# Second FFN product with the GELU blocks as weights: result in token layout, no spread and no transposed eviction

**Trace summary.** The page is one execution under the profiler, slowest core; times in us unless marked ns, Lnnn a source line. Parts: engine busy times, 40 slices in busy tenths (PEclk is TensorE's granted clock), DMA queues, the critical chain, the costliest instruction groups (busy, mean ns, idle before and its releaser), DMA issues.

```text
span 216.2 us, 4299 instructions
## 1 busy us (share of the span) xinstructions
PE 208.2 (96%) x1453; PEld 170.0 (79%) x1453; DVE 132.5 (61%) x468; ACT 122.2 (57%) x208; POOL 4.5 (2%) x27
## 2 busy tenths in 40 slices
PE   7999999989899999999999999999999999999990
PEld 3899999964469879779779689689699599576750
DVE  1454433435364768868868868858958732877642
ACT  2454334336674386495595594594682896386420
POOL 2000000012200000000000000000000000000000
PEclk9999999999999999999999999999999999999999
DMA  6463530000000000000000000000000000023335
GB/s 151 90 155 66 122 64 0 0 0 0 3 3 0 0 3 0 5 0 0 0 0 0 0 0 0 0 0 0 0 0 0 3 2 0 0 77 113 99 112 171
DMA packets 14868, 6.69 MB, mean 31 GB/s; under 512 B 7912, under 2 KB 14792, under 8 KB 14856
## 3 DMA queue, kind: packets, MB, share of 16 engines
q1 hardware_dynamic: 14568, 6.27, 11.1%
q10 hardware_dynamic: 288, 0.27, 0.4%
HBM read 3.48 MB, written 3.06 MB: 30 GB/s over the span
## 4 chain that ended last, share of the span: by engine, by line
PE 95%; DVE 1%; issue 1%; ACT 1%; DVEq 0%; ACTq 0%
PE bank L493 30%; PE bank L363 15%; PE bank L476 8%; PE bank L477 7%; PE bank L478 7%; PE bank L525 5%; PE bank L316 4%; PE bank L573 3%; PE bank L512 3%; PE bank L513 3%; PE bank L439 2%; PE bank L448 2%; PE bank L333 1%; PE bank L338 1%; PE bank L456 1%
## 5 line engine op out<-in xcount | busy, mean ns | idle before, releaser
L493 PE MATMUL bank<-z,e 128*128 128x129 f32 (+1 forms) x576 | 69.3, 276 | 0.0
L493 PEld LDWEIGHTS bank<-z,e 128*128 128x128 f32 (+1 forms) x576 | 67.3, 190 | 0.9
L676 ACT ACTIVATE e<-bank,shift_c 128x746 f32<-128x746 f32 x48 | 42.3, 882 | 25.4 <-PE bank L478 23.9
L477 PE MATMUL bank<-zt_lo,zt_hi 128*128 128x373 f16 x96 | 30.8, 321 | 0.1
L478 PE MATMUL bank<-zt_hi,zt_lo 128*128 128x373 f16 x96 | 30.8, 321 | 0.0
L476 PE MATMUL bank<-zt_hi 128*128 128x373 f16 x94 | 30.4, 324 | 0.2
L722 ACT ACTIVATE g<-bank,fc_bias 128x374 f32<-128x374 f32 x32 | 15.7, 574 | 11.0 <-PE bank L513 11.0
L637 ACT ACTIVATE y<-bank,bias_c 128x373 f32 (+1 forms) x16 | 9.1, 572 | 20.0 <-PE bank L363 20.0
L795 DVE BATCH_NORM_STATS2 bn<-y (+1 forms) x16 | 8.8, 548 | 17.9 <-ACT y L637 17.9
L690 ACT ACTIVATE n<-h,ln_off,ln_rstd 128x128 f32<-128x128 f32 x48 | 19.3, 487 | 0.0
L929 DVE TENSOR_SCALAR z<-h,ln_mean,ln_rstd 128x128 f32<-128x128 f32 x42 | 11.4, 343 | 10.4 <-ACT h L668 10.4
(11 more groups left out here) (137 smaller groups left out, 295.0 us busy)
## 6 DMA issues: line engine op xcount, KB each, us to landing
out<-r SPq DMA_DIRECT2D x8, 256.0 KB
xin<-in_x SPq DMA_DIRECT2D x8, 160.0 KB
out<-r SPq DMA_DIRECT2D x8, 117.0 KB
xin<-in_x SPq DMA_DIRECT2D x8, 74.4 KB
xin<-in_x SPq DMA_DIRECT2D x16, 32.0 KB
fc_rows<-in_L_ffn_fc_w SPq DMA_DIRECT2D x1, 256.0 KB, 3.2
xin<-in_x SPq DMA_DIRECT2D x8, 29.2 KB
wpad<-in_L_tok_W ACTq DMA_DIRECT2D x1, 200.0 KB, 3.3
```

The lines of the kernel that those rows point to most:

```text
L477: nc.tensor.matmul(dst, zt_hi[:, at:at + P], zt_lo[:, cols], start=False, stop=False)
L493: last = nc.tensor.matmul(o_ps[:, par, j * (C + 1):(j + 1) * (C + 1)], e[0:rows, k, tile_cols(i):tile_cols(i) + P], z[zu][0:rows, k, :], s ...
L676: nc.scalar.activation(e[:, i, 0:T].rearrange("p (a n) -> p a n", a=2), s_ps[:, i % 2, :, 0:NP], ACT.Exp, bias=shift_c[:, :]).then_inc(e_o ...
```

**Old kernel.**

| what | value |
|---|---|
| median of 3 runs | 218.06 us (217.8 to 218.76) |
| profiled execution, its own time | 219.49 us |
| span in the trace | 216.2 us |
| granted TensorE clock, mean | 0.998 |
| PE busy (matmul) | 208.2 us, 96% |
| PEld busy (weight load) | 170.0 us, 79% |
| DVE busy | 132.5 us, 61% |
| ACT busy | 122.2 us, 57% |
| chain that ended last, by engine | PE 95%, DVE 1%, issue 1%, ACT 1% |

**Task.**

```python
h = _L0_tok_ref(x, W, b, gamma, beta)          # x (8, 750, 80) -> h (8, 746, 128): 5-tap context product, relu, batch norm
h = h + _L0_attn_ref(_layernorm(h, axis=-1))   # softmax(z z^T) z over 746 tokens, per batch
h = h + _L0_ffn_ref(_layernorm(h, axis=-1), fc1_w, fc1_b, fc2_w, fc2_b)

def _L0_ffn_ref(x, fc1_w, fc1_b, fc2_w, fc2_b):
    ll, lh, hl, hh = _haar_dwt2(x)             # ll (8, 373, 64)
    ll_up = _interp_linear_last(ll, c)         # 64 -> 128
    h = jax.nn.gelu(jnp.einsum('bfc,hc->bfh', ll_up, fc1_w) + fc1_b, approximate=False)   # hidden 512
    ll_new = jnp.einsum('bfh,oh->bfo', h, fc2_w) + fc2_b
    return _haar_idwt2(ll_new, lh, hl, hh)     # only ll changes: each of four outputs gets 0.5 * (ll_new - ll)
```

**Change tried.**

`project` now takes blocks of `g` (128 hidden units x 128 pairs) as weights and streams fc2 (64 columns): three blocks times four hidden groups are twelve fp32 products per batch, and the result has pairs on partitions. `spread`, its constant and `u_sb` are gone. fc2 is scaled by 0.5 when it is evicted. A new VectorE operation in `band` forms 0.5 * (bias - ll) in token layout for each batch; `band_change` adds it to the product and doubles the columns, and `finish` adds to `r` from SBUF. The last batch is finished and stored block by block. `g` is padded to 384 columns.

```diff
-        g = [sb(f"g{u}", [P, KC, NPE]) for u in range(2)]
-        u_sb = [sb(f"u_sb{u}", [P, NB * P]) for u in range(2)]
+        g = [sb(f"g{u}", [P, KC, NB * P]) for u in range(2)]
+        less_ll = sb("less_ll", [P, B, NB, CH])
+        change = [sb(f"change{u}", [P, NB, C]) for u in range(2)]
...
-        u_ps = bank67
-        d_ps = bank45
+        d_ps = bank67[:, :, 0:NB * CH].rearrange("p u (j c) -> p u j c", c=CH)
+        d_last_ps = bank03[:, 0:NB, 0:CH]
...
-            sp.wait_ge(o_ok, B)
-            store_blocks(B - 1)
-            sp.wait_ge(o_ok, B + 1)
+            for j in range(NB - 1):
+                sp.wait_ge(o_ok, B + j)
+                sp.dma_start(out_v[B - 1, P * j:P * j + P, :],
+                             r[:, B - 1, j, :, :].rearrange("p t c -> p (t c)")).then_inc(out_done, 16)
+            sp.wait_ge(o_ok, B + NB - 1)
             store_rest(B - 1)
...
             def project(b, u):
-                if isinstance(b, int) and b < 2:
+                if b < 2:
                     pe.wait_ge(ll_t_ok, B)
                 else:
-                    pe.wait_ge(u_ok, b - 1)
-                for k in range(KC):
-                    pe.wait_ge(g_ok, KC * b + k + 1)
-                    rows = slice(CH * (k % 2), CH * (k % 2) + CH)
-                    last = nc.tensor.matmul(u_ps[rows, u, 0:NPE], fc2_t[:, k, :], g[u][:, k, :],
-                                            start=(k < 2), stop=(k >= KC - 2))
-                last.then_inc(u_mm, 1)
+                    pe.wait_ge(change_ok, b - 1)
+                pe.wait_ge(g_ok, KC * b + KC)
+                for j in range(NB):
+                    dst = d_last_ps[:, j, :] if b == B - 1 else d_ps[:, u, j, :]
+                    for k in range(KC):
+                        last = nc.tensor.matmul(dst, g[u][:, k, P * j:P * j + P], fc2_t[:, k, :],
+                                                start=(k == 0), stop=(k == KC - 1))
+                    if b == B - 1:
+                        last.then_inc(d_last_mm, 1)
+                if b < B - 1:
+                    last.then_inc(d_mm, 1)
...
-            def spread(b, u):
-                pe.wait_ge(u_ok, b + 1)
-                if isinstance(b, int) and b == 0:
-                    pe.wait_ge(h2_ok, 2 * B)
-                elif b > 1:
-                    pe.wait_ge(o_ok, b - 1)
-                for j in range(NB):
-                    last = nc.tensor.matmul(d_ps[:, u, C * j:C * j + C], u_sb[u][:, P * j:P * j + P], dup,
-                                            start=True, stop=True)
-                last.then_inc(d_mm, 1)
...
+                dve.wait_ge(half_bias_ok, 1)
+                bias = fc2_bias[:, :].unsqueeze(1).broadcast_to((P, NB, CH))
+                nc.vector.scalar_tensor_tensor(less_ll[:, b, :, :], ll2[:, :, :], -0.25, bias, ALU.mult, ALU.add)\
+                  .then_inc(less_ok, 1)
...
             def band_change(b, u):
-                nc.vector.scalar_tensor_tensor(u_sb[u][:, 0:NPE], u_ps[:, u, 0:NPE], fc2_bias[:, :],
-                                               ll_t[:, b, :].bitcast(FP32), ALU.add, ALU.subtract)\
-                  .then_inc(u_ok, 1)
+                cv = change[u][:, :, :].rearrange("p j (c two) -> p j c two", two=2)
+                dv = d_ps[:, u, :, :].unsqueeze(3).broadcast_to(cv.shape)
+                lv = less_ll[:, b, :, :].unsqueeze(3).broadcast_to(cv.shape)
+                nc.vector.tensor_tensor(cv, dv, lv, ALU.add).then_inc(change_ok, 1)
...
+            def finish_last(b, u):
...
+                for j in range(NB):
+                    dve.wait_ge(d_last_mm, j + 1)
...
+                    nc.vector.tensor_tensor(cv, dv, lv, ALU.add).then_inc(change_ok, 1)
+                    dve.wait_ge(change_ok, b + j + 1)
+                    rv = r[:, b, j, :, :]
+                    nc.vector.tensor_tensor(rv, change[u][:, j, :].unsqueeze(1).broadcast_to(rv.shape), rv, ALU.add)\
+                      .then_inc(o_ok, 1)
```

More of the change, by code:

```diff
@@ L65, in tower_kernel @@
         warm = sb("warm", [P, 512], FP16)
-        cst = sb("cst", [P, 2 * P])
-        interp2, dup = cst[:, 0:P], cst[:, P:2 * P]
+        interp2 = sb("interp2", [P, P])[:, :]
         ident = sb("ident", [P, P])[:, :]
@@ L76, in tower_kernel @@
         fc2_rows = sb("fc2_rows", [CH, HID])
-        fc2_bias = sb("fc2_bias", [P, 1])
+        fc2_bias = sb("fc2_bias", [P, CH])
         shift_c = sb("shift_c", [P, 1])
@@ L126, in tower_kernel @@
         r = sb("r", [P, B, NB, 2, C])
-        g = [sb(f"g{u}", [P, KC, NPE]) for u in range(2)]
-        u_sb = [sb(f"u_sb{u}", [P, NB * P]) for u in range(2)]
-        fc1_raw = g[0][:, 1:3, :].rearrange("p k n -> p (k n)")[:, 0:HID]
+        g = [sb(f"g{u}", [P, KC, NB * P]) for u in range(2)]
+        less_ll = sb("less_ll", [P, B, NB, CH])
+        change = [sb(f"change{u}", [P, NB, C]) for u in range(2)]
+        fc1_raw = sb("fc1_raw", [P, HID])[:, :]
         bank03 = ps("bank03", [P, 4, 512])
@@ L201, in tower_kernel @@
         q_ok, ll2_ok, ll_hi_ok, ll_lo_ok = sem("q_ok"), sem("ll2_ok"), sem("ll_hi_ok"), sem("ll_lo_ok")
+        less_ok, half_bias_ok = sem("less_ok"), sem("half_bias_ok")
         r_ok = sem("r_ok")
@@ L207, in tower_kernel @@
         g_ok = sem("g_ok")
-        u_mm, u_ok, d_mm, o_ok = sem("u_mm"), sem("u_ok"), sem("d_mm"), sem("o_ok")
+        d_mm, d_last_mm, change_ok, o_ok = sem("d_mm"), sem("d_last_mm"), sem("change_ok"), sem("o_ok")
         block = ctx.enter_context(nc.Block())
@@ L240, in _ @@
             load_x(2, 0)
-            sp.dma_start(cst[:, :], consts[:, 0:2 * P]).then_inc(cst_in, 16)
+            sp.dma_start(interp2, consts[:, 0:P]).then_inc(cst_in, 16)
             sp.dma_start(fc1_rows[:, :, :], fc1_w.rearrange("(k p) c -> p k c", p=P)).then_inc(fc_in, 16)
@@ L250, in _ @@
                   .then_inc(col_in, 16)
-            sp.dma_start(fc2_bias[0:CH, :], fc2_b.rearrange("(p a) -> p a", a=1)).then_inc(col_in, 16)
+            sp.dma_start(fc2_bias[:, :], fc2_b.rearrange("(a n) -> a n", a=1).broadcast_to([P, CH])).then_inc(col_in, 16)
             with sp.Fori(2, B // 2) as i:
@@ L268, in _ @@
                 store_rest(b)
-            sp.wait_ge(o_ok, B)
-            store_blocks(B - 1)
-            sp.wait_ge(o_ok, B + 1)
+            for j in range(NB - 1):
[3 more added lines that the diff above has]
+            sp.wait_ge(o_ok, B + NB - 1)
             store_rest(B - 1)
-            sp.wait_ge(out_done, 32 * B)
+            sp.wait_ge(out_done, 16 * (2 * (B - 1) + NB))
         @block.gpsimd
@@ L290, in _ @@
             pool.memset(e[:, :, T:], 1.0)
-            pool.memset(u_sb[0][:, NPE:], 0.0)
-            pool.memset(u_sb[1][:, NPE:], 0.0).then_inc(r_ok, 1)
+            pool.memset(g[0][:, :, NPE:], 0.0)
+            pool.memset(g[1][:, :, NPE:], 0.0).then_inc(r_ok, 1)
             for u in range(2):
@@ L582, in _ @@
             project(1, 1)
-            spread(0, 0)
             hidden(3)
             project(2, 0)
-            spread(1, 1)
             hidden(4)
             project(3, 1)
-            spread(2, 0)
             hidden(5)
             project(4, 0)
-            spread(3, 1)
             hidden(6)
-            pe.wait_ge(o_ok, 4)
+            pe.wait_ge(h2_ok, 2 * B)
             transpose_ll(B - 1, ll_last_ps)
             project(5, 1)
-            spread(4, 0)
             hidden(7)
             project(6, 0)
-            spread(5, 1)
             project(7, 1)
-            spread(6, 0)
-            spread(7, 1)
         @block.scalar
@@ L656, in _ @@
             nc.scalar.activation(fc1_t[:, :], fc1t_ps, ACT.Copy).then_inc(fct_ok, 1)
-            nc.scalar.activation(fc2_t[:, :, :], fc2t_ps.rearrange("p (k c) -> p k c", c=CH), ACT.Copy)
+            nc.scalar.activation(fc2_t[:, :, :], fc2t_ps.rearrange("p (k c) -> p k c", c=CH), ACT.Copy, scale=0.5)
             def normalise_channels(b):
@@ L718, in gelu @@
                 if b >= 2:
-                    act.wait_ge(u_mm, b - 1)
+                    act.wait_ge(d_mm, b - 1)
                 for k in range(KC):
                     act.wait_ge(f_mm, KC * b + k + 1)
-                    nc.scalar.activation(g[u][:, k, :], f_ps[:, k, 0:NPE], ACT.Gelu,
+                    nc.scalar.activation(g[u][:, k, 0:NPE], f_ps[:, k, 0:NPE], ACT.Gelu,
                                          bias=fc1_bias[:, k:k + 1]).then_inc(g_ok, 1)
@@ L771, in _ @@
             nc.vector.memset(warm[:, :], 0.0).then_inc(warm_ok, 1)
-            nc.vector.memset(fc2_bias[CH:, :], 0.0)
             dve.wait_ge(w_in, 16)
@@ L827, in _ @@
             nc.vector.tensor_scalar(bn_mean_neg[:, :], bn_mv[:, 0:1], -1.0, None, ALU.mult)
+            nc.vector.tensor_scalar(fc2_bias[:, :], fc2_bias[:, :], 0.5, None, ALU.mult).then_inc(half_bias_ok, 1)
             dve.wait_ge(bn_rstd_ok, 1)
@@ L1007, in band_change @@
             def band_change(b, u):
-                dve.wait_ge(u_mm, b + 1)
+                dve.wait_ge(d_mm, b + 1)
```

(39 more changed lines are left out.)

**Effect.** Change in run time: +0.55%.

The changed kernel takes 219.17 us (median of 20 runs, 218.85 to 219.59) against 218.09 us of the kernel before in the same 20 rounds: a ratio of 1.0055, 95% interval 1.0041 to 1.0068. It is 1.08 us slower. The profiled execution took 219.38 us with a span of 217.6 us at a granted clock of 1.0; the span before was 216.2 us.

The account below looks back on a forecast made before the run. The prediction took TensorE time per batch as the bound from about 184 us to the last product. Eight batches adding 3.4 us, less 1.3 us at the end, gave +2.1 us: likeliest 220.2 us, range 216.8 to 223.

Parts of the forecast that it names:

- The bound: From about 184 us to the last product, TensorE never stops; its time per batch counts, not VectorE's evictions.
- The load sets the pace: In the new project products, a 128-column weight load occupies some 108 ns however little streams; about 2.7 us per batch.
- The rival of the prediction: Project's 64-column stream sets the pace: 1.35 us per batch, about 209.4 us; faster by over 0.5% had chance 0.18.
- a series of load and stream: Follow-up rival for project: load and stream add up; 3.9 us per batch with doubled stream, 1.95 us with halved load.
- The term for TensorE: Project and spread, 2.28 us per batch, become about 2.7 us; 8 batches add about 3.4 us.
- The term for the end: After the last product, blockwise finishing shortens the end from 5.1 us to about 3.9 us: 1.3 us back.
- The sum: Whole kernel: +3.4 - 1.3 = +2.1 us, likeliest 220.2 us; slower by over 0.5% had chance 0.68.

**Why the prediction was right in its mechanism and too high in its size.**

The main cause of the slower time is the weight load of the second FFN product. Each batch now loads 24 fp32 weight records of 128x128 (twelve products of two records), and each record takes 109 ns however few columns stream behind it. That is 2.63 us per batch, against 1.41 us for the old product and 0.87 us for the old transposing product together. TensorE is busy without a stop from the first of these products to the last, so this stage grew from 26.84 to 29.93 us.

**The bound.** The prediction said that this stage is TensorE's alone and that VectorE's evictions do not count. That held: there is no idle time before any of the 192 loads. VectorE's work in the FFN did not shrink: evictions and adds of the eight batches take 12.6 us before and after, since each batch still has one eviction (0.56 us instead of 0.61 us) and one add (0.96 us). With the longer stage its waits for the products grew from 6.7 to 9.5 us. The new VectorE operation of 0.35 us in attention made the eviction behind it 0.13 us later, but the product that reads this eviction begins 2.4 us after it is done, and no later than without the operation.

**The load sets the pace.** The prediction took the pace from the attention product (112 ns per record with 129 columns) and said that 64 streamed columns would not make it faster. Two runs show it. With 128 columns streamed behind the same loads, a batch took 2.68 instead of 2.63 us. With 64 instead of 128 weight columns per load and the stream left alone, the pace fell from 109 to 59 ns and the span from 217.6 to 210.8 us. The rival of the prediction, that the shorter stream would halve the batch to 1.35 us and give 209.4 us, is refuted, as is a series of load and stream. The run with half the weight columns also writes only half of the result. That this writing sets the pace is unlikely: with 128 columns streamed, twice as much is written, and the pace only went from 109 to 112 ns.

The Trainium skill's page "TensorE: Matmul & The Clock Gate", section "LDWEIGHTS (loading the stationary operand)", lets a load's time grow with its columns and not with its rows, as about columns / 1.2 in ns; by an estimate from that figure, 128 columns take 107 ns and 64 take 53 ns. The paces of 109 and 59 ns here lie near it. The load's own records do not: they last 192 and 138 ns, and only their difference of 54 ns fits.

**The term for TensorE was too large.** 2.7 us per batch was forecast and 2.62 to 2.63 us measured. The forecast went by the attention product's 112 ns; its own estimate of the load, 108 ns, would have given 2.6 us. Added up over the chain of waits, the products of eight batches grew from 18.1 to 21.0 us, 2.9 us where 3.4 us was forecast. The other 0.2 us of the stage's 3.09 us were not in the forecast: they lie in the first FFN product, whose first record takes 0.23 us behind the new products and mostly took 0.17 us before.

**The term for the end was a little too small.** Forecast was 1.3 us back, though its own 5.1 and 3.9 us differ by 1.2 us; measured were 1.5 us, from 5.1 to 3.6 us between the last product and the end of the span. The prediction took 1.89 us of VectorE work for time behind the last product, but this work began 0.75 us ahead of that product's end. It also counted one issue behind the last product, where the trace has three. The reason given, blockwise finishing, is half of the gain: with the last batch finished whole again, the end was 4.3 us. The other 0.8 us fit something that the prediction had not named. The old transposing product is gone, and the batch before the last is now added 1.1 us ahead of the last product's end, where it was added 0.2 us behind it, so that its stores are issued earlier too. That this is the cause is a reading of the traces, and no run changed it alone. So this term came out near the forecast in part by luck.

**The sum.** Forecast was +2.1 us and 220.2 us; the time grew by 1.08 us to 219.17 us. The two terms as measured give +1.6 us. The stage also began 0.19 us earlier; over the traces of this study its start lies between 183.63 and 184.24 us, so that this can be scatter. That leaves the +1.4 us that the spans show (median 216.0 us in 11 runs of the kernel before, 217.4 us in 20 of the changed one).

The rest lies outside the span. In the 20 runs of the changed kernel the time exceeds the span by 1.75 to 1.83 us. In the 11 runs of the kernel before it does so by 2.06 to 2.11 us five times and by 2.95 to 3.36 us six times. With the lower group the sum comes out: 1.4 us less 0.3 us is 1.1 us. The 20 runs before that the 1.08 us are counted from have no spans on record, but their times fall into two groups as well: 14 lie between 217.24 and 218.28 us and six between 218.76 and 219.32 us. What makes this part differ was not found and was not tried; the prediction had carried over a constant difference between time and span, and that was a further fault. The ratio of the times, 1.0055 (1.0041 to 1.0068), says slower, but whether by more than 0.5% is not settled.

**What to carry to other kernels.**

When the operands of a product trade places, count weight loads before streamed columns: with fp32 blocks of 128 columns each record costs about 109 ns here, so streaming 64 columns is as dear as streaming 128. A product that removes a second one can still lose where TensorE is the limit, and work on an engine that waits anyway is no measure of the gain. At the end of a kernel, ask of each operation whether it still runs under the last product. Finishing by blocks gave 0.7 us here; the 0.8 us beside it fit the batch before being finished earlier, which no run changed alone.

**What the runs showed of the hardware that was not expected.**

A record with a full 128x128 load and 128 streamed columns costs 112 ns (2.68 us / 24), and one with 64 columns 109 ns: load and stream of successive records hide each other almost fully. The Trainium skill's page "TensorE: Matmul & The Clock Gate", section "The mechanism" of its part on packing, says in one sentence that a load overlaps a running product only when the row groups differ, and in another that a load into the background weight buffer is pulled ahead too. All these loads fill the whole array, and they overlap all the same; the measurement fits the second sentence and not the first. Which buffer they went to, no run shows.

The number of columns alone does not set how long a load's record lasts. In the changed kernel, fp32 products that transpose by the identity load 128 columns as well:

```profile
L459 PEld LDWEIGHTS bank<-ident,ll_hl 128*128 128x128 f32 x2 | 0.3, 142 | 0.0
```

Their records last 142 ns, against 192 ns of the new products' loads.

The part of the time that lies outside the span is no constant of the chip: 2.1 to 3.4 us for the kernel before, in two groups, and 1.7 to 1.8 us for the changed one and the three variants of it, in their profiled runs. A difference of 0.5% between two kernels should therefore be read from times and spans both.
